# A two-stage transformer kernel on one core: the loop written out, and the context of self attention turned

**Profile.** How to read it: one execution, slowest core, us unless ns; L and a number is a source line. 1 busy time by engine, 2 the same in 40 slices (tenths; PEclk the granted TensorE clock), 3 DMA queues, 4 the chain that set the end, 5 groups by cost and what they waited for, 6 DMA issues and landing times. The chain is left out here.

```text
span 1080.2 us, 23088 instructions
## 1 busy us (share of the span) xinstructions
PE 941.4 (87%) x6588; PEld 776.7 (72%) x6588; DVE 775.2 (72%) x2025; ACT 670.7 (62%) x2066; POOL 486.2 (45%) x718
## 2 busy tenths in 40 slices
PE   5787899989979997999799979998999779897884
PEld 4466688768867886788678866886788668776763
DVE  2456877787778777878687868788878766577663
ACT  2466677567746774677467746775776466564562
POOL 4165612273336333642364236424544453535683
PEclk9999999999989999999899989999999898899897
DMA  8700000010101000100010001000010321312273
GB/s 247 168 11 8 23 9 21 19 30 19 24 20 31 19 23 20 31 22 20 20 31 22 20 20 30 24 18 11 21 41 17 106 67 44 79 44 59 62 211 96
DMA packets 79007, 48.77 MB, mean 45 GB/s; under 512 B 11834, under 2 KB 75837, under 8 KB 78880
## 3 DMA queue, kind: packets, MB, share of 16 engines
q1 hardware_dynamic: 74080, 38.08, 13.9%
q0 software_dynamic: 4800, 9.08, 2.6%
HBM read 20.48 MB, written 19.17 MB: 37 GB/s over the span
## 5 line engine op out<-in xcount | busy, mean ns | idle before, releaser
L1639 POOL TENSOR_TENSOR p_a<-p_a,rden_a 128x512 f32<-128x512 f32 x128 | 133.2, 1041 | 319.0 <-DVE rden_a L1251 318.3
L1054 ACT ACTIVATE p_a<-ps_sa,nmax_a 128x128 f32<-128x128 f32 x512 | 146.0, 371 | 63.8 <-DVE nmax_a L1236 61.9
L1066 ACT ACTIVATE pt_a<-ps_ta 128x512 f32<-128x512 f32 x128 | 77.0, 602 | 119.0 <-PE ps_ta L712 119.0
L897 PEld LDWEIGHTS ps_ob<-v_b,pt_b 128*128 128x128 f32 x1024 | 125.2, 193 | 1.2 <-issue 1.0
L897 PE MATMUL ps_ob<-v_b,pt_b 128*128 128x9 f32 x1024 | 124.1, 248 | 0.0
L1378 DVE COPY pt_b<-ps_tb 128x512 f32<-128x512 f32 x128 | 88.2, 689 | 48.2 <-PE ps_ob L897 47.7
L1247 DVE TENSOR_REDUCE den_a<-p_a 128x4 f32<-128x512 f32 x128 | 87.0, 680 | 49.2 <-ACT p_a L1054 49.0
L1131 ACT ACTIVATE p_b<-ps_sb,nmax_b 128x128 f32<-128x128 f32 x344 | 99.2, 383 | 35.4 <-DVE nmax_b L1371 32.8
L1724 POOL DMA_INDIRECT picked<-ys,xt x78 | 79.0, 1013 | 80.9 <-ACT ys L1171 64.9
L1236 DVE TENSOR_REDUCE nmax_a<-ps_sa 128x4 f32<-128x512 f32 x128 | 87.5, 683 | 29.3 <-PE ps_sa L668 26.9
L1242 DVE TENSOR_TENSOR g_lo<-ps_ga,g_hi 128x512 fp32r<-128x512 f32 x128 | 86.5, 676 | 7.3 <-ACT g_hi L1071 6.7
(11 more groups left out here) (275 smaller groups left out, 2548.1 us busy)
## 6 DMA issues: line engine op xcount, KB each, us to landing
k_diag<-k_stk SPq DMA_DIRECT2D x128, 64.0 KB
xt<-lists SPq DMA_DIRECT2D x78, 66.0 KB, 1.8
lists<-pad_row SPq DMA_DIRECT2D x1, 4884.0 KB, 21.3
c<-picked SPq DMA_DIRECT2D x16, 256.0 KB, 3.8
x_in<-in_x SPq DMA_DIRECT2D x8, 256.0 KB, 3.5
moe_in<-in_L_ffn_w SPq DMA_DIRECT2D x2, 1024.0 KB, 8.9
resid<-acc SPq DMA_DIRECT2D x8, 256.0 KB
cr<-resid SPq DMA_DIRECT2D x7, 256.0 KB, 4.0
```

What stands on the lines that cost most here:

```text
L897: mm = pe.matmul(ob[:, c:c + EB + 1], pt_b[:, h, :], v_b[:, b, Q4 * t + h, :], start=True, stop=True)
L1054: a = act.activation(p_a[:, u % 2, h, :], sa[:, tok(h)], ACT.Exp, bias=nmax_a[:, u % 2, h:h + 1])
L1639: pool.tensor_tensor(p_a[:, u % 2, :, :], p_a[:, u % 2, :, :], rden_a[:, u % 2, :].unsqueeze(2).to_broadcast([P, Q4, P]), ALU.mult).then_i ...
```

**Old kernel.**

| | before |
|---|---|
| median of 3 runs | 1081.47 us |
| the profiled execution | 1081.95 us, span 1080.2 us |
| TensorE matmul busy | 941.4 us (87%) |
| TensorE weight load busy | 776.7 us (72%) |
| VectorE busy | 775.2 us (72%) |
| ScalarE busy | 670.7 us (62%) |
| GpSimd busy | 486.2 us (45%) |

**Computes.**

```python
h = layernorm(x)
x = x + cross_attention(h, ctx, Wq, Wk, Wv, Wo) + bo          # 16 heads of 64
y = layernorm(x)
h = layernorm(y) * ln1_scale + ln1_shift
# self attention, 16 heads of 8, causal:
scores = einsum('bqhd,bkhd->bhqk', h @ wq, h @ wk)
attn = softmax(where(mask, -inf, scores) / sqrt(8))
y = y + einsum('bhqk,bkhd->bqhd', attn, h @ wv) @ wo + bo
h = layernorm(y) * ln2_scale + ln2_shift
y = y + top2_mixture(h, gate_w, w1, w2, w3)
out = x + y
```

**Patch.** Three things. The hardware loop goes: all iterations are written out. Self attention's scores, transposes and context get tables of places of their own, and other tables of places change with them. The context of self attention is turned: the values (128x32, nine columns of use, padded) are stationary, in one quarter of the array for each of the four heads, and the transposed probabilities stream, 128 columns. The result comes out with heads along the partitions, so for each sequence ScalarE copies the bank to SBUF and TensorE transposes it back in four transposes before VectorE normalises.

```diff
-B_SLOTS = {4: (2, 3, 5), 5: (2,), 6: (1, 2), 7: (1, 4), 9: (3,), 10: (0, 3), 11: (0, 2), 12: (0, 3), 13: (0, 3), 14: (1, 4)}
+B_SCORES = ((4, 2), (4, 3), (4, 5), (5, 2), (6, 1), (6, 2), (7, 1), (7, 4), (9, 3), (10, 0), (10, 3), (11, 0), (11, 2), (12, 0), (12, 3), (12, 5))
+B_TRANS = ((4, 5), (5, 2), (6, 1), (6, 2), (7, 1), (7, 4), (9, 3), (10, 0), (10, 3), (11, 0), (11, 2), (12, 0), (12, 3), (13, 0), (13, 3), (14, 1))
+B_CTX = ((5, 2), (6, 1), (6, 2), (6, 5), (7, 4), (9, 3), (10, 0), (10, 2), (11, 0), (11, 2), (12, 0), (12, 3), (13, 0), (13, 3), (14, 0), (14, 3))
+BACK_PLACES = ((7, 2), (10, 4), (12, 5), (14, 4))
+SECOND = (5, 5, 5, 5, 5, 5, 5, 5, 5, 5, 5, 5, 5, 5, 5, 5)
...
     def iterations(eng, body):
 
-        for it in range(-1, FIRST_LOOP):
-            body(it)
-        with eng.Fori(FIRST_LOOP, LAST_LOOP + 1) as it:
-            body(it)
-        for it in range(LAST_LOOP + 1, NG + 2):
+        for it in range(-1, NG + 2):
             body(it)
...
-        v_b = sb("v_b", [P, NB, HEADS, EB + 1])
+        v_pad = sb("v_pad", [P, NB, HEADS * (EB + 1) + 24])
+        v_b = v_pad[:, :, 0:HEADS * (EB + 1)].rearrange("p b (h c) -> p b h c", h=HEADS)
...
-        arena = sb("arena", [P, 24 * KB // 4])
-        a0 = nc.sbuf_base - 24 * KB
+        arena = sb("arena", [P, 23 * KB // 4])
+        a0 = nc.sbuf_base - 23 * KB
+        back_b = at("back_b", [P, Q4, P], F32, a0 + 21 * KB)
...
+            def scores_b(it, s, w):
+
...
+            def transposes_b(it, u):
+
+                pe.wait_ge(expb_done, (it - 1) * STEPS + u + 1)
+                if u == 0:
+                    pe.wait_ge(stk_dve, (it - 1) * Q4 + 2)
+                if between(u, HBT_GAPS[1]):
+                    pe.wait_ge(hbf_done, (it - 1) * 2 + 2)
+                if between(u, V_GAPS[1]):
+                    pe.wait_ge(vals_done, (it - 1) * 2 + 2)
+                if between(u, STACK_GAPS[5]) or between(u, STACK_GAPS[7]):
+                    pe.wait_ge(stk_dve, (it - 1) * Q4 + 3 + between(u, STACK_GAPS[7]))
+                if (n_due := due(it - 1, STEPS, u)) is not None:
+                    pe.wait_ge(ptb_done, n_due)
+                for h in range(Q4):
+                    mm = pe.transpose(tb[:, tok(h)], p_b[:, u % 2, h, :], ident[:])
+                mm.then_inc(tb_done, 1)
+
+            def context_b(it, u):
+
+                b, t = divmod(u, Q4)
+                if u in (0, 8):
+                    pe.wait_ge(vals_done, (it - 1) * 2 + u // 8 + 1)
+                if u == 0:
+                    if (n_due := due(it - 1, ROUTE, -ROUTE + 11)) is not None:
+                        pe.wait_ge(route, n_due)
+                if t == 0:
+                    if (n_due := due(it - 1, NB, b)) is not None:
+                        pe.wait_ge(ob_norm, n_due)
+                pe.wait_ge(ptb_done, (it - 1) * STEPS + u + 1)
+                for h in range(Q4):
+                    c = (EB + 1) * (Q4 * t + h)
+                    mm = pe.matmul(ob[32 * h:32 * h + 32, tok(t)], v_pad[:, b, c:c + 32], pt_b[:, h, :], start=True, stop=True)
+                mm.then_inc(ob_done, 1)
+
+            def back_b_transposes(it, b):
+
+                pe.wait_ge(obt_done, (it - 1) * NB + b + 1)
+                for t in range(Q4):
+                    mm = pe.transpose(ob[:, tok(t)], back_b[:, t, :], ident[:])
+                mm.then_inc(back_done, 1)
+
             def unit_b(it, s, k):
-                w = b_slot(s, k)
-                if w is None:
-                    return
...
-                if w >= 3:
-                    b, t = divmod(w - 3, Q4)
-                    if w in (3, 11):
-                        pe.wait_ge(vals_done, (it - 1) * 2 + w // 8 + 1)
-                    if w == 3:
-                        if (n_due := due(it - 1, ROUTE, -ROUTE + 11)) is not None:
-                            pe.wait_ge(route, n_due)
-                    if t == 0:
-                        if (n_due := due(it - 1, NB, b)) is not None:
-                            pe.wait_ge(ob_norm, n_due)
-                    if (n_due := due(it - 1, STEPS, w - 2)) is not None:
-                        pe.wait_ge(ptb_done, n_due)
-                    for h in range(Q4):
-                        c = (EB + 1) * (Q4 * t + h)
-                        mm = pe.matmul(ob[:, c:c + EB + 1], pt_b[:, h, :], v_b[:, b, Q4 * t + h, :], start=True, stop=True)
-                    mm.then_inc(ob_done, 1)
+                for w in range(STEPS):
+                    if B_SCORES[w] == (s, k):
+                        scores_b(it, s, w)
+                for u in range(STEPS):
+                    if B_TRANS[u] == (s, k):
+                        transposes_b(it, u)
+                for u in range(STEPS):
+                    if B_CTX[u] == (s, k):
+                        context_b(it, u)
+                for b in range(NB):
+                    if BACK_PLACES[b] == (s, k):
+                        back_b_transposes(it, b)
 
...
             def unit_b(it, s, k):
-                w = b_slot(s, k)
-                if w is None:
-                    return
-                if w < STEPS:
-                    act.wait_ge(maxb_done, (it - 1) * STEPS + w + 1)
-                    if (n_due := due(it - 1, STEPS, w - 1)) is not None:
-                        act.wait_ge(tb_done, n_due)
-                    for h in range(Q4):
-                        a = act.activation(p_b[:, w % 2, h, :], (psb, sa)[b_bank(w, not live(it))][:, tok(h)], ACT.Exp, bias=nmax_b[:, w % 2, h:h + 1])
-                    a.then_inc(expb_done, 1)
+                for w in range(STEPS):
+                    if B_SCORES[w] == (s, k):
+                        act.wait_ge(maxb_done, (it - 1) * STEPS + w + 1)
+                        if (n_due := due(it - 1, STEPS, w - 1)) is not None:
+                            act.wait_ge(tb_done, n_due)
+                        bank = (psb, sa)[b_bank(w, not live(it))]
+                        for h in range(Q4):
+                            a = act.activation(p_b[:, w % 2, h, :], bank[:, tok(h)], ACT.Exp, bias=nmax_b[:, w % 2, h:h + 1])
+                        a.then_inc(expb_done, 1)
+                for u in range(Q4 - 1, STEPS, Q4):
+                    if B_CTX[u] == (s, k):
+                        act.wait_ge(ob_done, (it - 1) * STEPS + u + 1)
+                        act.activation(back_b[:], ob[:].rearrange("p (t q) -> p t q", t=Q4), ACT.Copy).then_inc(obt_done, 1)
 
...
             def unit_b(it, s, k):
-                w = b_slot(s, k)
-                if w is None:
-                    return
-                if w < STEPS:
-                    dve.wait_ge(sb_done, (it - 1) * STEPS + w + 1)
-                    dve.tensor_reduce(nmax_b[:, w % 2, :], (psb, sa)[b_bank(w, not live(it))][:].rearrange("q (h k) -> q h k", h=Q4), AX, ALU.max,
-                                      negate=True).then_inc(maxb_done, 1)
-                if 2 <= w <= STEPS + 1:
-                    if (n_due := due(it - 1, STEPS, w - 1)) is not None:
-                        dve.wait_ge(tb_done, n_due)
-                    if (n_due := due(it - 1, STEPS, w - 2)) is not None:
-                        dve.wait_ge(ob_done, n_due)
-                    dve.tensor_copy(pt_b[:], tb[:].rearrange("p (h q) -> p h q", h=Q4)).then_inc(ptb_done, 1)
-                if w >= 3 and (w - 3) % Q4 == Q4 - 1:
-                    b = (w - 3) // Q4
-                    if (n_due := due(it - 1, STEPS, w - 2)) is not None:
-                        dve.wait_ge(ob_done, n_due)
-                    o = ob[:, 0:(EB + 1) * HEADS].rearrange("q (h c) -> q h c", h=HEADS)
-                    dve.reciprocal(rden_b[:], o[:, :, EB]).then_inc(rdenb_done, 1)
-                    dve.wait_ge(rdenb_done, (it - 1) * NB + b + 1)
-                    dve.tensor_tensor(o_b[:, b % 2, :].rearrange("q (h d) -> q h d", h=HEADS), o[:, :, 0:EB],
-                                      rden_b[:].unsqueeze(2).to_broadcast([P, HEADS, EB]), ALU.mult).then_inc(ob_norm, 1)
+                for w in range(STEPS):
+                    if B_SCORES[w] == (s, k):
+                        dve.wait_ge(sb_done, (it - 1) * STEPS + w + 1)
+                        bank = (psb, sa)[b_bank(w, not live(it))]
+                        dve.tensor_reduce(nmax_b[:, w % 2, :], bank[:].rearrange("q (h k) -> q h k", h=Q4), AX, ALU.max,
+                                          negate=True).then_inc(maxb_done, 1)
+                for u in range(STEPS):
+                    if B_TRANS[u] == (s, k):
+                        dve.wait_ge(tb_done, (it - 1) * STEPS + u + 1)
+                        if (n_due := due(it - 1, STEPS, u)) is not None:
+                            dve.wait_ge(ob_done, n_due)
+                        dve.tensor_copy(pt_b[:], tb[:].rearrange("p (h q) -> p h q", h=Q4)).then_inc(ptb_done, 1)
+                for b in range(NB):
+                    if BACK_PLACES[b] == (s, k):
+                        dve.wait_ge(back_done, (it - 1) * NB + b + 1)
```

(99 more changed lines are left out.)

**Forecast.** The prediction took TensorE to set the pace and subtracted 22 us for the turned context, 16 us for the loop and 4 us for the places from 1081 us, giving 1039 us, range 1017 to 1059 us.

**Outcome.** Run time went down by 3.7%.

The changed kernel takes 1041.7 us (median of four runs, 1041.09 to 1043.56) beside 1081.95 us for the kernel before on the same chip: a ratio of 0.9627, interval 0.9592 to 0.9663, or 40.3 us less.

What follows compares the result with a forecast made beforehand.

Steps and rivals of the forecast that it cites:

- TensorE bounds the kernel, and time taken out of its queue comes back almost whole: Between two loop boundaries TensorE is busy 87.98 of 90.50 us; saved time returns almost whole until VectorE, at 81%, interferes.
- The turned context was said to take 0.5 us a unit: Self attention's context, per unit of four heads: 0.5 us instead of 0.82, saving 38 to 45 us over 128 units.
- The net gain on TensorE: Self attention's context: 38 to 45 us saved, less 14 us for 128 new transposes, leaves 24 to 31 us.
- About 22 us of it on the path: Self attention's context: of TensorE's net 24 to 31 us, about 22 us was counted as shortening the run.
- 4 us for the places: Separate places for self attention's scores, transposes and context remove some waits on freshly made tiles: 4 us in the sum.
- The loop at 4 us a jump, 16 us: Hardware loop's four jumps back: matmul records missing and lower clock around each; writing it out saves 4 us each, 16 in all.
- The way to the other side: Each batch's last context: TensorE stands 2 us, 32 times, for eviction, transposes, normalisation; 64 us lost, near 1103 us; slower 0.03.
- the 26 us for context and places: Self attention: the 22 us counted on the path for the turned context together with 4 us for separate places.

**Why the prediction's total held and its terms did not add.**

**The main cause.** Two things make the 40.3 us. Writing the loop out, alone, took the kernel from 1082.2 to 1060.6 us, 21.6 us. Turning the context and moving the places took it on to 1041.7 us, 18.9 us more: TensorE, which sets the pace, has less to do (busy 901.3 us over the run, beside 941.4 before and 940.1 with only the loop written out), since self attention's context takes 54.6 us instead of 124.1 and the transposes back add 20.4. The turn paid only with the new places: with the old tables of places it gave 1069.1 us, and the new places with the old context gave 1079.7 us, both slower than the 1060.6 us of the loop alone. The shares depend on the order: in the changed kernel the loop is worth 13.1 us and not 21.6 (1054.8 us with it put back).

**TensorE bounds the kernel, and time taken out of its queue comes back almost whole: right on what bounds, too hopeful on what comes back.** From the kernel with only the loop written out to the changed one, TensorE went from 96.3 busy of 102.9 us to 92.0 of 99.8 (means of the iterations at clock 1.00). Its idle time grew from 6.6 to 7.8 us, so the 4.3 us of work saved came back as 3.1. With the turned context in the old places 3.5 us were saved (92.7 busy), and nothing came back: the iteration took 103.4 us.

**The turned context was said to take 0.5 us a unit: too much.** It takes 0.35 us (0.82 before), and 54.6 us over 128 units. I had taken the cross attention's form, 64 columns and two matmuls side by side at 0.58 us, and stopped short of what four side by side bring. The net gain on TensorE was put at 24 to 31 us; its busy time fell by 40.1 us in all, by 38.8 us from the kernel with only the loop written out. The weight loads show where it comes from: in an iteration they take 2.5 us for the context where they took 15.6. The Trainium skill, page "TensorEngine Tiling (Array Packing)", section "Performance Considerations", proposes to swap stationary and streaming operand and use four column tiles where the dimension streamed so far is 32. The trace agrees that this form is the faster one for the nine columns here, padded to 32: the context's matmul busy time fell by 2.3 times (124.1 to 54.6 us).

**About 22 us of it on the path, and 4 us for the places, as terms that add: wrong in kind.** They do not add. Turned context with old places cost 8.5 us (1060.6 to 1069.1), new places with the old context cost 19.1 us (1060.6 to 1079.7), both together gain 18.9. In the old places TensorE's work fell and the iteration got no shorter, for it stood 1.9 us an iteration waiting for ScalarE's copy of the context bank and 1.4 us for the last normalisation, 26.4 us in the whole run. In the changed kernel these two waits take 2.3 us in all. With self attention's new places and every other table as before they take 4.1 us and the kernel took 1049.9 us, so these places are worth 19.2 us and the other tables add the last 8 us. The Trainium skill, page "TensorEngine Tiling (Array Packing)", section "PSUM Bottleneck", warns that the evacuation may become the limit once the array is packed. The trace agrees in part: with the old places TensorE waited 16.5 us for the copy, but ScalarE was busy only 72.7 of 103.3 us, so it was the copy's turn in ScalarE's queue that held TensorE and not the copying's amount.

**The loop at 4 us a jump, 16 us: right in mechanism, and no fixed size.** Written out it brought 21.6 us in the kernel before and 13.1 us in the changed one, 5.4 and 3.3 us a jump, on both sides of the 4 us. Before, TensorE was busy 1.2 to 1.9 us in the 6 us at a jump and had a granted clock of 0.50, that is 1.2 GHz, for 7 to 10 us; in the changed kernel with the loop put back it is 1.2 to 1.3 us in 4 us, and half clock for 4 to 7 us. With TensorE's own jump removed alone the kernel took 1073.8 us, 8.4 us less: its idle time in an iteration fell from 8.7 to 7.0 us, but the other engines' jumps still starved it at the boundary and the clock still read 0.50 behind it. The Trainium skill, page "Advanced Engine Details and Errata", section "Control Flow Timing", states about 51 ns for a branch and 108 ns for a compare and branch; here VectorE and ScalarE do nothing for about 2 us around theirs, far more than either figure, and the measurement decides. No row separates the branch itself from whatever else ends at the jump.

**The way to the other side: right in kind, far smaller.** Standing 2 us at each of 32 transposes back would have cost 64 us. In the changed kernel TensorE waits 1.5 us in all for that copy; with the old places it is 16.5 us over the run, 1.8 us at the longest.

**Why 1039 us came within 3 us of 1041.7, partly by luck.** Taken with the loop first and the rest behind it, the loop's 16 us was 5.6 us too small and the 26 us for context and places 7 us too large. Taken with context and places first, the loop kept, they brought some 27 us (1054.8 us) and the 26 us was about right, while the 16 us was 2.9 us too large for the 13.1 that were left. Each part done alone beside the kernel before gives 21.6 and some 27 us, 49 together; done both they give 40.5. The forecast had no term for this overlap of 8.5 us, and its loop term, too small for the loop alone, made up for most of that. Inside the 26 us luck helped again: TensorE's gain was taken too small, and the places, without which none of it arrives, were put at 4 us.

**What stays open.** Why the old context in the new places also loses 7 us in the expert rows at the end, why some iterations see the clock fall without a jump, and why the loop costs less in the changed kernel, was not tried. Nor was the loop written out on every engine but TensorE, or the turned context in the old places with only its transposes back moved later.

**What to carry to other kernels.**

When all engines follow one list of places, a cheaper form on the bounding engine and the places of its consumers are one change: timed apart, with the loop written out, each half here was slower than neither. Two changes that ease the same stretch do not add: the loop was worth 21.6 us before the other change and 13.1 us behind it. Put the first reader of a new copy so late that the copying engine, busy with its own queue, has come to it. Where a loop is written out, do it on all engines: TensorE alone brought 8.4 of 21.6 us, since the engines left in the loop starve it at the jump.

**What the hardware showed that I had not expected.**

- A hardware loop's jump costs the kernel 3.3 to 5.4 us in which VectorE, ScalarE and TensorE run dry one after another. In the kernel before, an iteration behind a jump has 2.1 us more idle time of TensorE (8.7 beside 6.6) and 2.6 us of work that takes longer (98.9 beside 96.3), at a granted clock of 0.50 behind the jump.
- Four float32 matmuls of 128x32 by 128x128 in the four quarters of the array hold TensorE's queue for 0.35 us, against 0.82 us for four of 128x128 by nine columns: the weight loads, not the columns streamed, made the old form dear.
- The clock can fall with no jump: one iteration of the kernel with only its loop written out reads 0.97 and takes 105.1 us, its neighbours 102.9 and 103.3 at 1.00. In the 12 us before the fall TensorE was busy 9.0 us; ahead of the next boundary it was busy 9.8 of 12 us and the clock stayed.
